# Expert results scattered per tile and read back by plain transfers, instead of stored per tile and gathered

**Profile.** One profiled execution on the slowest core, in us unless ns is written; L12 is line 12 of the kernel. 1 busy time (PEld: TensorE's weight loads), 2 busy tenths in 40 slices (PEclk: granted clock), 3 DMA queues, 4 the chain that ended last, 5 costly groups with the idle time before them and its releaser, 6 DMA issues.

```text
span 1277.6 us, 36893 instructions
## 1 busy us (share of the span) xinstructions
PE 1114.3 (87%) x14528; PEld 798.5 (63%) x14528; DVE 907.0 (71%) x1818; ACT 797.1 (62%) x1467; POOL 592.5 (46%) x1213
## 2 busy tenths in 40 slices
PE   5768899999999999999988989986879878798991
PEld 1113566776677676667777767775545445698990
DVE  5866889997899997899987777784447666252232
ACT  4756888886897896898876676663334333232430
POOL 2334466665567655666755764654010104104304
PEclk9878999998999998999999999997689998898996
DMA  4012262221222222122212222321001103398982
GB/s 151 1 43 68 56 164 54 55 72 45 54 62 62 54 49 77 47 59 66 60 44 73 75 53 63 63 46 28 13 12 24 28 9 126 113 300 278 323 304 55
DMA packets 131661, 106.33 MB, mean 83 GB/s; under 512 B 60112, under 2 KB 119376, under 8 KB 131232
## 3 DMA queue, kind: packets, MB, share of 16 engines
q1 hardware_dynamic: 129440, 99.76, 27.7%
q0 software_dynamic: 2048, 4.20, 1.0%
HBM read 84.06 MB, written 15.73 MB: 78 GB/s over the span
## 4 chain that ended last, share of the span: by engine, by line
PE 52%; DVE 20%; issue 12%; POOL 6%; ACT 5%; DMA 3%; SPq 2%; POOLq 0%; DVEq 0%; ACTq 0%
PE bank L1051 6%; PE pair L731 5%; DVE vc L1498 3%; PE bank L1058 3%; PE pair L695 3%; DVE AM L1568 3%; PE bank L1005 3%; DVE kc L1498 3%; PE bank L833 2%; PE bank L878 2%; PE pair L663 2%; PE bank L825 2%; PE pair L849 2%; PE bank L772 2%; POOL xs L2006 2%
## 5 line engine op out<-in xcount | busy, mean ns | idle before, releaser
L1952 POOL TENSOR_TENSOR SU<-SU 128x14 f32<-128x14 f32 (+6 forms) x448 | 155.3, 347 | 34.9
L1956 POOL TENSOR_TENSOR SU<-SU 128x14 f32<-128x14 f32 (+6 forms) x448 | 152.3, 340 | 35.1
L1498 DVE SCALAR_TENSOR_TENSOR vc<-vy,conv,vc 128x512 f32<-128x512 f32 x192 | 151.9, 791 | 16.1 <-ACT vc L1193 15.7
L1498 DVE SCALAR_TENSOR_TENSOR kc<-ky,conv,kc 128x512 f32<-128x512 f32 x162 | 127.8, 814 | 10.7 <-ACT kc L1167 9.7
L2032 POOL TENSOR_TENSOR RR<-RR,nh 128x8 f32<-128x8 f32 x32 | 65.1, 2036 | 148.5 <-DVE RR L1640 148.4
L1838 DVE TENSOR_TENSOR vy<-bank,vc 128x512 f32<-128x512 f32 x46 | 31.8, 692 | 99.0 <-PE bank L1051 97.8
L731 PE MATMUL pair<-SM,KQ 64*128 64x128 f32 (+1 forms) x512 | 76.4, 376 | 20.4 <-DVE AM L1568 12.7
L695 PE MATMUL pair<-xnT,WQ 128*128 128x512 f32 x128 | 77.4, 688 | 0.2 <-DVE SM L1517 0.2
L1928 POOL TENSOR_TENSOR st<-st,nh 128x4 f32<-128x4 f32 x16 | 18.9, 1184 | 118.2 <-DVE st L1474 109.6
L663 PE MATMUL pair<-xnT,WQ 128*128 128x512 f32 x128 | 72.4, 651 | 1.6 <-ACT xnT L1155 0.8
L1801 DVE TENSOR_REDUCE SM<-pair 128x4 f32<-128x1024 f32 x32 | 39.1, 1222 | 41.9 <-PE pair L963 40.9
(11 more groups left out here) (315 smaller groups left out, 3213.9 us busy)
## 6 DMA issues: line engine op xcount, KB each, us to landing
AM<-in_wex_dram SPq DMA_DIRECT2D x32, 768.0 KB, 5.7
SM<-dscr SPq DMA_DIRECT2D x58, 256.0 KB, 3.7
V<-in_wex_dram SPq DMA_DIRECT2D x14, 768.0 KB, 5.0
et<-dscr SPq DMA_DIRECT2D x38, 256.0 KB, 3.8
SM<-fscr SPq DMA_DIRECT2D x64, 128.0 KB, 3.0
scratch<-AM SPq DMA_DIRECT2D x128, 48.0 KB, 1.8
SU<-scratch SPq DMA_DIRECT2D x256, 15.5 KB
xs<-idle SPq DMA_DIRECT2D x2, 1472.0 KB, 9.4
```

The lines of the kernel that those rows point to most:

```text
L1498: e.scalar_tensor_tensor(c, y[:, :, k:k + 256], conv[:, ct, k:k + 1], c, ALU.mult, ALU.add).then_inc(s_c, 1)
L1952: e.tensor_tensor(tmp[:, 0:k, 0:15 - k], sub[:, 0:k, k:k + 1].to_broadcast([128, k, 15 - k]), sub[:, k:k + 1, k + 1:16].to_broadcast([128, ...
L1956: e.tensor_tensor(sub[:, 0:k, k + 1:16], sub[:, 0:k, k + 1:16], tmp[:, 0:k, 0:15 - k], ALU.subtract).then_inc(s_su, 1)
```

**Timings so far.**

| what | before |
|---|---|
| median of 3 runs | 1275.1 us (1267.34 to 1277.25) |
| profiled execution, its time and its span | 1279.42 us, 1277.6 us |
| busy PE, DVE, ACT, POOL | 87%, 71%, 62%, 46% |
| busy PE of 50 us, 1050 to 1100 and 1150 to 1200 | 36.96 us, 44.10 us |
| busy PE of 38 us, 1240 to 1278 | 9.15 us |
| one pair of weighted adds into X (DVE) | 0.74 us |

**Task.**

```python
x = x + _L0_attn_ref(_layernorm(x), ...)   # gated delta rule, 16 heads
x = x + _L0_ffn_ref(_layernorm(x), ...)    # x @ sign(weight).T
x = x + _L1_attn_ref(_layernorm(x), ...)   # causal softmax attention, 16 heads
x = x + _L1_ffn_ref(_layernorm(x), ...)

def _L1_ffn_ref(x, Wr, Wg, Wu, Wd):        # E = 8 experts, K = 2 per token, DFF = 512
    scores = softmax(einsum('td,ed->te', xt, Wr))
    k_scores, k_ids = top_k(scores, K)
    k_w = k_scores / (k_scores.sum(-1, keepdims=True) + eps)
    combine = sum(one_hot(k_ids, E) * k_w[..., None], axis=1)
    g = einsum('td,efd->etf', xt, Wg)
    u = einsum('td,efd->etf', xt, Wu)
    out_e = einsum('etf,edf->etd', relu(g) * u, Wd)
    return einsum('te,etd->td', combine, out_e)
```

**Patch.** Every scattered row gets two more columns: the token's own number, and 0 or 1024 for its first or second choice. Rows of padding are set beforehand to a row number behind the results. VectorE adds the two columns of each tile's rows to an index ("place"), and GpSimd scatters the tile's result straight to the token's row in ys ("back"); it is read back by two plain transfers for half a set. As the column of the choice lies in the source of the scatters, a set's second eight scatters wait for the landing of the first eight. Scatters stand four to a tick (three in set 1) instead of two (about three). The buffers of loaded rows go from 8 to 6, those of results from 3 to 6. The buffers xs are cleared in the opening and no longer in step 2. When a new pair of sequences begins, its key factors are sent out between the block loads and its scaled keys are formed behind three of the 14 pairs of GpSimd's substitution instead of seven.

```diff
-            for h in range(8):
-                t = b + 5 + (2 * h // 3 if S else h)
-                at_tick(t, ("scat", S, h, t))
+            for m in range(16):
+                t = b + 5 + m // (3 if S else 4)
+                at_tick(t, ("scat", S, m, t))
...
-            at_tick(TILE[i] + 1, ("store", i))
+            at_tick(TILE[i], ("place", i))
+            at_tick({67: 70, 68: 73, 69: 73, 70: 73, 71: 73, 72: 73}.get(TILE[i] + 1, TILE[i] + 1), ("back", i))
...
-            b = TB[1] + 3 + 2 * t if t < 8 else TILE[-1] + 2 + t - 8
-            at_tick(b, ("res", t))
+            b = TB[1] + 3 + 2 * t if t < 8 else TILE[-1] + 2
+            if t % 4 == 0:
+                at_tick(b, ("res", t // 4))
...
 (SyncE)
                 for a in range(4):
+                    if new and a == 1:
+                        key_factors((n + 1) // NG)
                     e.wait_ge(s_bo[a], 16 * n + 16)
...
-                elif kind == "store":
-                    i, = a
-                    e.wait_ge(s_ye, i + 1)
-                    e.dma_start(ys_d[i // NS][128 * (i % NS):128 * (i % NS) + 128, :], YB[i % 3]).then_inc(l_ys[i % 3], 16)
+                elif kind == "res":
+                    u, = a
+                    S, half = u // 2, u % 2
+                    for k in range(NY):
+                        e.wait_ge(l_ys[k], 16 * len([i for i in range(NS * (S + 1)) if i % NY == k]))
+                    if S:
+                        e.wait_ge(s_xo, 8 * half + 8)
+                    for k in range(2):
+                        r = 1024 * k + 512 * half
+                        e.dma_start(GB[half][:, :, k, :], ys_d[S][r:r + 512, :].rearrange("(t p) n -> p t n", p=128)).then_inc(l_g[half], 16)
...
+            clear()
             factors(0)
...
-                if n == 2: clear()
...
 (ScalarE)
-                    if i >= 3:
-                        e.wait_ge(l_ys[i % 3], 16 * (i // 3))
-                    e.activation(YB[i % 3], bank[7][:, 0:128], ACT.Copy).then_inc(s_ye, 1)
+                    if i >= NY:
+                        e.wait_ge(l_ys[i % NY], 16 * (i // NY))
+                    e.activation(YB[i % NY], bank[7][:, 0:128], ACT.Copy).then_inc(s_ye, 1)
...
 (VectorE)
+                elif kind == "place":
+                    i, = a
+                    e.wait_ge(l_xs[i % NX], 16 * (i // NX) + 16)
+                    if i >= NX:
+                        e.wait_ge(l_ys[(i - NX) % NY], 16 * ((i - NX) // NY) + 16)
+                    e.tensor_scalar(IDX[i % NX], XSR[i % NX][:, 128:129], XSR[i % NX][:, 129:130], None, ALU.add).then_inc(s_place, 1)
...
 (GpSimd)
-                    if late and k == 7:
+                    if late and k == 11:
                         scaled(n + 1)
...
-                    if h == 0:
-                        e.wait_ge(l_zero, 32)
-                    for k in range(2):
-                        e.indirect_dma_start(xs_d[S], bass.IndirectOffsetOnAxis(ap=POS[S][:, k, h:h + 1], axis=0), XE[S][:, h, :],
-                                             None).then_inc(l_sc[S], 16)
-                elif kind == "res":
...
+                    if h == 0:
+                        if k == 0:
+                            e.wait_ge(l_zero, 32)
+                        else:
+                            e.wait_ge(l_sc[S], 128)
+                        e.memset(XE[S][:, :, 129], 1024.0 * k).then_inc(s_one, 1)
+                        e.wait_ge(s_one, 2 * S + k + 4)
+                    e.indirect_dma_start(xs_d[S], bass.IndirectOffsetOnAxis(ap=POS[S][:, k, h:h + 1], axis=0), XE[S][:, h, :],
+                                         None).then_inc(l_sc[S], 16)
+                elif kind == "back":
+                    i, = a
+                    e.wait_ge(s_ye, i + 1)
+                    e.wait_ge(s_place, i + 1)
+                    e.indirect_dma_start(ys_d[i // NS], bass.IndirectOffsetOnAxis(ap=IDX[i % NX], axis=0), YB[i % NY], None).then_inc(
+                        l_ys[i % NY], 16)
```

More of the change, by code:

```diff
@@ L25 @@
 LAY2 = 624
-NX = 8
+NX = 6
 def flat(a):
@@ L91, in program @@
         dscr = nc.dram_tensor("dscr", (2, H, 512), F32, kind="Internal").ap()
-        xs_d = [nc.dram_tensor(f"xs{i}", (NS * 128, 128), F32, kind="Internal").ap() for i in range(2)]
-        ys_d = [nc.dram_tensor(f"ys{i}", (NS * 128, 128), F32, kind="Internal").ap() for i in range(2)]
+        xs_d = [nc.dram_tensor(f"xs{i}", (NS * 128, 130), F32, kind="Internal").ap() for i in range(2)]
+        ys_d = [nc.dram_tensor(f"ys{i}", ((16 + NS) * 128, 128), F32, kind="Internal").ap() for i in range(2)]
         PP = sb("PP", [128, NJ, 64])
@@ L99, in program @@
         vy = sb("vy", [128, 2, 2, 259])
-        kc = sb("kc", [128, 2, 512])
+        KC = sb("kc", [128, 1040])
+        kc = KC[:, 0:1024].rearrange("p (a t) -> p a t", a=2)
         vc = sb("vc", [128, 2, 512])
-        et = sb("et", [128, 2, 512])
-        qb = sb("qb", [128, 2, 512])
+        ET = sb("et", [128, 1040])
+        et = ET[:, 0:1024].rearrange("p (a t) -> p a t", a=2)
+        QB = sb("qb", [128, 1040])
+        qb = QB[:, 0:1024].rearrange("p (a t) -> p a t", a=2)
         xT = sb("xnT", [128, 3, 512])
@@ L112, in program @@
         KQf, AMf, Vf = flat(KQ[:, :, :, :, :]), flat(AMt[:, :, :, :, :]), flat(Vt[:, :, :, :, :])
-        YFf, kyf, vyf, etf, qbf = flat(YF[:, :, :]), flat(ky[:, :, :, :]), flat(vy[:, :, :, :]), flat(et[:, :, :]), flat(qb[:, :, :])
-        Uf, kcf, vcf = flat(U[:, :, :, :]), flat(kc[:, :, :]), flat(vc[:, :, :])
+        YFf, kyf, vyf, etf, qbf = flat(YF[:, :, :]), flat(ky[:, :, :, :]), flat(vy[:, :, :, :]), ET[:, :], QB[:, :]
+        Uf, kcf, vcf = flat(U[:, :, :, :]), KC[:, :], flat(vc[:, :, :])
         lay2 = kyf[:, 0:LAY2]
@@ L142, in program @@
         CT = [Uf[:, 512 * i + 256:512 * i + 512] for i in range(2)]
+        PPf2 = flat(PP[:, :, :])[:, 376:376 + NX].bitcast(U32)
         XE = [a.rearrange("p (t n) -> p t n", t=8) for a in (etf, qbf)]
-        XSR = [kcf[:, 128 * k:128 * k + 128] for k in range(NX)]
+        XSR = [kcf[:, 130 * k:130 * k + 130] for k in range(NX)]
+        place = kyf[:, 880:888]
+        IDX = [PPf2[:, k:k + 1] for k in range(NX)]
         XST = [YFf[:, 384 + 128 * k:512 + 128 * k] for k in range(2)]
-        YB = [YFf[:, 640 + 128 * k:768 + 128 * k] for k in range(3)]
+        YB = [YFf[:, 640 + 128 * k:768 + 128 * k] for k in range(3)] + [SU[:, 128 * k:128 * k + 128] for k in range(3)]
+        NY = len(YB)
         RG = [vcf[:, 512 * k:512 * k + 512] for k in range(2)]
         HB = [vyf[:, 512 * k:512 * k + 512] for k in range(2)]
-        GB = [[Vf[:, 3072 + 256 * i + 128 * k:3072 + 256 * i + 128 * k + 128] for k in range(2)] for i in range(4)]
+        GB = [a.rearrange("p (t k n) -> p t k n", t=4, k=2) for a in (Vf[:, 3072:4096], AMf[:, 8192:9216])]
         WR = [AMf[:, 1536 * k:1536 * k + 1536] for k in range(4)] + [Vf[:, 1536 * k:1536 * k + 1536] for k in range(2)]
@@ L207, in program @@
         l_sc, l_xs, l_w, l_ys, l_g = (sem("l_sc0"), sem("l_sc1")), [sem(f"l_xs{k}") for k in range(NX)], [sem(f"l_w{k}") for k in range(6)], [
-            sem(f"l_ys{k}") for k in range(3)], [sem(f"l_g{k}") for k in range(4)]
+            sem(f"l_ys{k}") for k in range(6)], [sem(f"l_g{k}") for k in range(2)]
+        s_place = sem("s_place")
         s_et, s_xt, s_g, s_u, s_rg, s_h, s_y, s_ye, s_xo = (sem(f"s_{n}") for n in ("et", "xt", "g", "u", "rg", "h", "y", "ye", "xo"))
@@ L487, in spread, with blocks @@
                                 fscr[p % 2, GH * g + hh:GH * g + hh + 1, :].to_broadcast([64, 512])).then_inc(s_fb[sl], 16)
-            def blocks(n):
+            def blocks(n, new):
                 e.wait_ge(s_am, 6 * n + 6)
@@ L507, in weights @@
                 e.wait_ge(s_kconv[1], 3 * NN)
-                e.dma_start(lay2, lay2_d).then_inc(l_aw, 16)
+                e.dma_start(lay2, lay2_d[:, 0:LAY2]).then_inc(l_aw, 16)
+                e.dma_start(place, lay2_d[:, LAY2:LAY2 + 8]).then_inc(l_aw, 16)
             def clear():
-                e.wait_ge(s_set, NS_SET - 1)
-                z = idle[:, 0:256].bitcast(F32)
                 for S in range(2):
-                    e.dma_start(xs_d[S].rearrange("(i p) c -> p i c", p=128), z.unsqueeze(1).to_broadcast([128, NS, 128])).then_inc(l_zero, 16)
+                    e.dma_start(xs_d[S].rearrange("(i p) c -> p i c", p=128),
+                                lay2_d[:, LAY2 + 8:].rearrange("p (i c) -> p i c", i=NS)).then_inc(l_zero, 16)
             def replicate(q, k):
@@ L554, in item @@
                         e.wait_ge(s_et, i - NX + 1)
+                        e.wait_ge(s_place, i - NX + 1)
                     else:
@@ L586, in _ @@
                 if n + 1 < NN: exponents(n + 1)
-                blocks(n)
+                blocks(n, new and n + 1 < NN)
                 if n + 1 < NN and new:
-                    key_factors((n + 1) // NG)
                     spread(n + 1)
```

(23 more changed lines are left out.)

**Outcome.** New time over old: 0.9939, so faster.

| | before | changed |
|---|---|---|
| median of 20 runs | 1275.26 us (1266.56 to 1282.15) | 1268.22 us (1262.15 to 1273.65) |
| profiled execution, its span | 1277.6 us | 1260.9 us |
| busy PE, DVE, ACT, POOL | 87%, 71%, 62%, 46% | 88%, 72%, 63%, 48% |
| last tile's transpose to the end of the span | 35.61 us | 22.12 us |

The changed kernel takes 0.9939 of the time before (95% interval 0.9921 to 0.9958): 7 us less. The two profiled executions lie 17 us apart, since the one of before is a long one of its kernel and the one after a short one; what follows therefore compares stretches inside the traces, and totals only by medians.

The account below looks back on a forecast made before the run. Behind 1060 us TensorE was taken to wait mostly for GpSimd's indirect transfers. From 1275: 12 less (end), 3.5 and 5.5 more (set openings), 2 less (clearing, keys) gave 1270; 1269 was said as bubbles may be shorter, range 1256 to 1280.

Parts of the forecast that it names:

- the parts at the experts: Behind 1060 us: the end 12 us less, set 0's opening 3.5 us and set 1's 5.5 us more.
- the earlier keys meet hardly any TensorE wait: At three set changes: earlier keys save little TensorE waiting; with the clearing in the opening, 2 us less together.
- The end: After the last tile: one scatter and four plain transfers replace sixteen gathers on GpSimd; 12 us less.
- Set 0's opening: Before tile 0: GpSimd's statistics stand behind all sixteen scatters, at 1091 us; tile 0 comes some 3.5 us later.
- Set 1's opening: Tiles 19 to 23 wait for result scatters of tiles 13 to 18, deferred behind the last row scatter; 5.5 us more.
- The other side: Tiles 19 to 23: vector and scalar engines stall, TensorE's clock drops; set 1 costs 16 us, about 1281; slower 0.09.
- the clearing in the opening: Kernel's opening: clearing falls where DMA is idle; 2 us less together with the earlier keys.

**Why the prediction was right in total and wrong in its terms.**

The time moved the way that was forecast, 1275 to 1268 us where 1269 stood. Three of the four terms were off, and it is luck that they cancelled: the parts at the experts, forecast to gain 3 us together, gained nothing that shows, and the earlier keys, forecast at 2 together with the clearing, gained all 7.

**The main cause.** The gain comes from the new set's scaled keys, which GpSimd now forms behind three pairs of its substitution instead of seven. The kernel before with this part of the change alone (the earlier place and the earlier send of the factors) took 1268.66 us, 0.9934 (0.9909 to 0.9959) of its time; the changed kernel without it took 1275.32, 0.9993 (0.9969 to 1.0017). The place alone gave 0.9961 (0.9939 to 0.9983), the earlier send alone nothing that shows (1.0021, 0.9996 to 1.0046). Mechanism, from the traces: before, TensorE stood still 2.1 us at the first set change and 1.8 us at the second until the scaled keys were there, and behind each pause its granted clock fell. Two products that take 1.12 us at the high level took 2.07 (1.2 instead of 2.4 GHz), at the first change for 10 us: from 287.8 to 297.7 us the granted clock is 0.51. So a pause of 2 us cost 6.1 us at the first change (53.8 to 47.6 from the keys of step 7 to those of step 9) and 4.4 at the second (52.1 to 47.7). The Trainium skill, "TensorE: Matmul & The Clock Gate", Part 1, says that the clock of the array has these two levels and follows how busy TensorE has been; the granted clock agrees, 0.70 in the 17 us from 283 on before, 1.00 with the keys alone. These 10.5 us are those of one long execution of the kernel before; with the earlier send alone, pauses of 2.2 us left 51.4 and 51.2 us there, and the medians gained 7.

**The step that failed: "the earlier keys meet hardly any TensorE wait", 2 us together with the clearing.** The step was read from stretches beside the set changes (315 to 380, 505 to 570, 700 to 760 us), where no wait is longer than 1.2 us, and not from the changes themselves. The page of the profile had the sign. Its row of the granted clock, in 40 slices, falls to 8 in the slices from 287 and 479 us before (the 10th and the 16th digit, the first two set changes), and not in the changed kernel (second line):

```profile
PEclk9878999998999998999999999997689998898996
```

```profile
PEclk9888899999999999999999999997789988699898
```

And I counted no price of a pause beyond its own length, which here was 2 us of 6.

**The end: right.** I had put it at 12 us less; the last tile's transpose to the end of the span fell from 35.61 to 22.12, 13.5 us. All kernels with the new end have 22.1 to 22.4, the kernel before with the earlier keys alone has 35.65.

**Set 0's opening: right cause, too small.** I had 3.5 us, for GpSimd's statistics, which now stand behind all sixteen scatters. They came where I had put them, 25.5 us behind the first scatter (25 forecast), but the stretch from the first scatter to tile 0 grew by 6.7 us (30.5 to 37.2). The missing part is mostly the clock again: TensorE waited 11.0 us, and behind it the work up to tile 0 took 9.5 us instead of 6.8, at a granted clock of 0.68 instead of 1.00; 64 products that take 1.96 us before took 3.62. (The wait of tile 0's own rows was 5.4 us before; the 5.9 that I had taken for it is tile 23's.) From tile 0 to tile 2 there were 2.1 us more (6.8 to 8.9). With set 0's scatters two to a tick instead of four, which lets the statistics into the wait for the first eight scatters to land, the stretch was 29.4 us and the kernel took 1260.31. With that wait taken away and the statistics still behind all sixteen, it was 30.8. So the loss needs both the wait and the statistics behind it, and the wait does no harm to set 0 where other work fills it.

**Set 1's opening: right cause, too large.** I had 5.5 us, for tiles that wait for result scatters behind the last scatters of rows. The wait for tile 23's rows was there before as well (5.9 us); the new wait of 6.5 us for a result buffer comes one tile earlier and takes its place, but for 1.0 us. From tile 21 to tile 24 it takes 19.0 us instead of 17.2, 1.8 more. Without the landing wait, by a second source for the second eight scatters, it was 14.9.

**The sum.** The end's 13.5 less, 6.7 and 2.1 more for set 0, 1.8 for set 1 and 1.0 more in the tiles behind it make about 2 us less in the profiled pair for all that was done to the experts. The three other traces of the old expert part (the kernel before with the earlier keys, with the place alone and with the send alone) are shorter there than the kernel before's own, 29.0 to 29.5 us up to tile 0 and 15.8 to 16.0 from tile 21 to 24; against them the openings lose 13.2 to 13.7 us, as much as the end gains. The changed kernel without the earlier keys, level with the kernel before, says the same. Without the landing wait the whole took 1256.07 us, 12 below the changed kernel. The gain of the end is real, then, and was eaten by the two openings.

**The other side** that I had named, 16 us at set 1, came in its mechanism and not in its price. Vector and scalar engines do stall in turn at tiles 19 to 23 (ScalarE 7.3 and 3.2 us, VectorE 8.2 and 5.6), and TensorE comes back at its low level (0.50 in the 3.6 us from 1167.4). But TensorE itself waits 6.5 us once, and before it came back at the low level behind tile 23's wait too (0.54 in the 6.2 us from 1175.8).

Of the clearing in the opening nothing was measured by itself. DMA was not idle there, as I had it (a share of 0.36 in the first 40 us before), but the clearing is in the kernel that came out level with the one before, so its part is within what that shows.

**What to carry to other kernels.**

Look at the granted clock of short stretches, not at busy time: a pause of 2 us in a dense stretch cost up to three times its length, and moving one small operation by four places in another engine's queue took it away. When a wait is put into a queue that is served in order, ask what stands behind it: here tile 0 came 7 us later with the statistics behind the scatters and their wait, and no later with them between. A change with parts at both ends of a kernel should be run in halves, since here a gain of 13.5 us and losses of nearly the same size hid behind a third part that made the result.

**What the runs showed of the hardware.**

A pause of 1.8 us of TensorE was followed by a lower granted clock (0.81 over the 18 us from 478), and one of 2.1 us by 10 us at the low level; the pauses of 0.6 and 0.7 us that the set changes still have with the earlier place were not. In the kernel with only the earlier send, a pause of 2.18 us was followed by the low level for less than 4 us (286.1 to about 289.8), so that the same pause does not always cost the same. The third set change shows it too: pauses of 1.2 and 1.1 us there left the clock at 1.00 in the kernel before (from 694.9 to 705), while with the earlier keys alone pauses of 1.2 and 1.6 us were followed by 0.54 over the 6 us from 687, and that change gained nothing.

An indirect scatter of 128 rows of 520 bytes holds GpSimd for 0.97 us and the next one starts 1.27 us after it. The data of a set's sixteen had landed 5.2 and 5.8 us after the start of the last one in the kernel before, and in the changed kernel GpSimd stood idle 4.8 and 5.7 us between the two eights.
